# Decoder layer on one core: token sums held to blocks, norms one slot earlier, products and head transposes reordered

### Which function is being tuned?

```python
x = x + attn(layernorm(x))       # 16 heads of 32; q, k scaled to length 1; |i-j| <= 16 and even
x = x + xattn(layernorm(x), ctx) # q@Wq+bq, k@Wk+bk, v@Wv+bv; softmax(q k^T) v, one head of 512
gate = einsum('bsd,hd->bsh', layernorm(x), w_gate / 127)   # hidden 1536
up   = einsum('bsd,hd->bsh', layernorm(x), w_up / 127)
x = x + einsum('bsh,dh->bsd', silu(gate) * up, w_down / 127)
```

### What does the change do?

It has five parts. The token sums 0 to 3 run at blocks 45, 50, 54 and 58 and wait until TensorE has finished that many blocks; before, they stood at 45, 48, 52 and 55 in GpSimd's program and waited only for the last scores. The second half of the feed-forward statistics and the norms stand one slot earlier, with the load and the roots that belong to them. In the first sequence, product 2 stands ahead of the first heads on all three engines; the head transposes of the next sequence at slot 14 stand behind a value projection; the split of the output weights stands at slot 2 on ScalarE. TensorE runs seven multiplications, whose result nobody reads, ahead of its first transpose.

```diff
@@ -49,6 +49,7 @@
 UN = HG * ST
 LATE = (7, 15)
 NCHAIN = 11
+NWARM = 7
 NR = 4
 LEAD = 20
 SRING = 20
@@ -90,7 +91,7 @@
                 if not s:
                     yield ("ob",)
                 yield from (("kt", s, 2), ("qt", s, 2))
-            if n == 14 and more:
+            if n == 14 and s and more:
                 yield from (("kt", s + 1, 0), ("qt", s + 1, 0))
             if n == 12 and more:
                 yield ("len", s + 1, 0)
@@ -113,6 +114,8 @@
             else:
                 if more:
                     yield ("v", s + 1, 0, t)
+                if n == 14 and not s:
+                    yield from (("kt", s + 1, 0), ("qt", s + 1, 0))
                 for m in query_parts(s, n):
                     yield ("z", s - 1, m)
                 for j in context_parts(s, n):
@@ -688,9 +691,9 @@
             product_hi(1)
             act.wait_ge(consts, CONSTS)
             act.wait_ge(set_lo, VALUES)
+            product_hi(2)
             heads_hi(0, 0)
             heads_hi(0, 1)
-            product_hi(2)
             product_hi(3)
             exp(0, 0)
             for s in range(NS):
@@ -737,7 +740,7 @@
                             cross.act_ct(act, (n - FIRST + 2) // 2)
                         for j in context_parts(s, n):
                             cross.act_scores(act, j)
-                    if not s and n in (0, 3):
+                    if not s and n in (0, 2):
                         part_hi(WO if n else VALUES)
                     if n in (3, 4, 5, 6) and more:
                         norm1(s + 1, n - 3)
@@ -957,8 +960,8 @@
             product_lo(0)
             product_lo(1)
             dve.wait_ge(consts, CONSTS)
+            product_lo(2)
             heads_lo(0, 0)
-            product_lo(2)
             product_lo(3)
             for s in range(NS):
                 more = s + 1 < NS
@@ -1092,6 +1095,11 @@
                     last = PE.transpose(out[:, P * k:P * k + P], xn_of(norm)[:, P * k:P * k + P], ident[:])
                 last.then_inc(filled, 1)
 
+            def warm_up():
+
+                for _ in range(NWARM):
+                    PE.matmul(score[:, 3, 0:WIN], ident[:], band[:], start=True, stop=True)
+
             def project_qk(s, p, t):
                 out = take(("qk", s, p, t))
                 if p == 0:
@@ -1202,6 +1210,7 @@
                 last.then_inc(filled, 1)
 
             pe.wait_ge(consts, CONSTS)
+            warm_up()
             transposes("x", 0, 0)
             transposes("x", 0, 1)
             project_qk(0, 0, 0)
@@ -1220,9 +1229,9 @@
             product(0)
             project_v(0, 0, 3)
             product(1)
+            product(2)
             heads(0, 0)
             heads(0, 1)
-            product(2)
             product(3)
             pe.wait_ge(prod_lo, 2)
             scores(0, 0)
@@ -1264,6 +1273,8 @@
                     else:
                         if more:
                             project_v(s + 1, 0, t)
+                        if n == 14 and not s:
+                            heads(s + 1, 0)
                         for m in query_parts(s, n):
                             project_query(s - 1, m)
                         for j in context_parts(s, n):
@@ -1426,7 +1437,7 @@
     RESULT_AT = {CK * (g + 1) + 1 + t: ST * g + t for g in range(NS - 2) for t in range(ST)}
     RESULT_AT.update({CK * (NS - 1) + i: ST * (NS - 2) + t for t, i in enumerate((2, 4, 6, 9))})
     RESIDUAL_AT = {CK * (g + 1) - (7 if g < NS - 1 else 4) + t: ST * g + t for g in range(NS) for t in range(ST)}
-    TOKENS_AT = {45: 0, 48: 1, 52: 2, 55: 3}
+    TOKENS_AT = {45: 0, 50: 1, 54: 2, 58: 3}
 
     def accs(j):
 
@@ -1488,7 +1499,7 @@
                 for i in range(NXR):
                     sp.wait_ge(x2_stored[i], 16)
                 ffn.sync_x(sp, 0, 0)
-            if j == 2 * CK + 6:
+            if j == 2 * CK + 5:
                 for i in range(NXR):
                     sp.wait_ge(x2_stored[i], 32)
                 ffn.sync_x(sp, 0, 1)
@@ -1521,10 +1532,11 @@
                 ffn.pool_weights(pool, 0, j - 32)
             if 38 <= j < 42:
                 ffn.pool_weights(pool, 1, j - 38)
-            if j == 40:
+            if j == 39:
                 ffn.pool_roots(pool)
             if j in TOKENS_AT:
                 pool.wait_ge(sc_ready, NSL)
+                pool.wait_ge(block_done, j)
                 ffn.pool_tokens(pool, TOKENS_AT[j])
         ffn.pool_rest(pool)
 
@@ -1740,11 +1752,11 @@
             if j == 37:
                 ffn.dve_weights(dve, 0, 1)
                 ffn.dve_weights(dve, 0, 2)
-            if j in (36, 40):
-                ffn.dve_stats(dve, (j - 36) // 4)
-            if 41 <= j < 45:
-                ffn.dve_norm(dve, 2 * (j - 41))
-                ffn.dve_norm(dve, 2 * (j - 41) + 1)
+            if j in (36, 39):
+                ffn.dve_stats(dve, (j - 36) // 3)
+            if 40 <= j < 44:
+                ffn.dve_norm(dve, 2 * (j - 40))
+                ffn.dve_norm(dve, 2 * (j - 40) + 1)
             if j in WEIGHTS_AT:
                 ffn.dve_weights(dve, 1, WEIGHTS_AT[j])
         for d in range(DK):
```

### What does the profiler show before the change?

The page is one execution under the profiler, slowest core; times in us unless marked ns, Lnnn a source line. Parts: engine busy times, 40 slices in busy tenths (PEclk is TensorE's granted clock), DMA queues, the critical chain, the costliest instruction groups (busy, mean ns, idle before and its releaser), DMA issues.

```text
span 1191.5 us, 17227 instructions
## 1 busy us (share of the span) xinstructions
PE 1151.1 (97%) x6432; PEld 935.4 (79%) x6432; DVE 872.4 (73%) x1352; ACT 548.3 (46%) x862; POOL 431.7 (36%) x383
## 2 busy tenths in 40 slices
PE   7999999999989999999999997999999998999998
PEld 6777778777767888888888885878778887888886
DVE  6666675684684657876687798875899878888775
ACT  5354454455364345554445444554444445444431
POOL 1255765665753300200020034022445842444431
PEclk9899999999989999999999998999999999999999
DMA  8001010200133434333334332223311111511101
GB/s 292 9 28 45 10 63 1 80 37 23 50 111 130 166 132 142 115 101 142 121 125 149 116 121 73 80 80 123 124 54 54 54 53 63 170 53 53 53 18 71
DMA packets 53570, 103.88 MB, mean 87 GB/s; under 512 B 4848, under 2 KB 17136, under 8 KB 52464
## 3 DMA queue, kind: packets, MB, share of 16 engines
q1 hardware_dynamic: 53488, 102.78, 25.8%
HBM read 85.99 MB, written 16.78 MB: 86 GB/s over the span
## 4 chain that ended last, share of the span: by engine, by line
PE 81%; DVE 9%; ACT 4%; issue 3%; POOL 3%; ACTq 0%; DVEq 0%; POOLq 0%
PE work L189 15%; PE work L190 14%; PE work L191 14%; PE score L189 4%; PE score L190 4%; PE score L191 4%; PE score L2523 4%; PE score L2524 4%; PE score L2525 4%; PE score L1165 2%; PE work L2523 2%; PE work L2525 2%; PE work L2524 2%; PE score L1179 1%; PE work L1092 1%
## 5 line engine op out<-in xcount | busy, mean ns | idle before, releaser
L508 POOL TENSOR_TENSOR probs<-probs,band 128x544 f32<-128x544 f32 (+1 forms) x64 | 92.4, 1444 | 87.3 <-ACT probs L639 87.0
L2196 POOL TENSOR_TENSOR hid<-fg,hid 128x512 fp32r<-128x512 f32 x48 | 84.4, 1778 | 106.5 <-ACT hid L2263 106.5
L189 PE MATMUL score<-pt_h,cn_h 128*128 128x512 f32 x256 | 101.8, 398 | 9.5 <-DVE pt_l L1672 5.9
L1512 POOL TENSOR_TENSOR xr<-xr,bv_row 128x512 f32<-128x512 f32 x16 | 27.3, 1731 | 228.1 <-DMA xr<-x_scratch 228.1
L190 PE MATMUL score<-pt_l,cn_h 128*128 128x512 f32 x256 | 100.6, 393 | 0.0
L191 PE MATMUL score<-pt_h,cn_l 128*128 128x512 f32 x256 | 100.5, 393 | 0.0
L189 PE MATMUL work<-x_q_h,ct_h 128*128 128x512 f32 x256 | 100.3, 392 | 0.0
L191 PE MATMUL work<-x_q_h,ct_l 128*128 128x512 f32 x256 | 99.7, 389 | 0.0
L190 PE MATMUL work<-x_q_l,ct_h 128*128 128x512 f32 x256 | 99.7, 389 | 0.0
L2402 DVE SCALAR_TENSOR_TENSOR fx<-work,fx 128x512 f32<-128x512 f32 x96 | 65.7, 685 | 40.2 <-PE work L191 40.2
L189 PE MATMUL work<-wqkv_h,xt_h 128*128 128x512 f32 (+1 forms) x256 | 94.0, 367 | 0.0
(11 more groups left out here) (254 smaller groups left out, 3176.1 us busy)
## 6 DMA issues: line engine op xcount, KB each, us to landing
ct_raw<-in_ctx_t SPq DMA_DIRECT2D x32, 512.0 KB, 4.6
cn_raw<-in_ctx_n SPq DMA_DIRECT2D x32, 512.0 KB, 3.8
w_stage<-in_wg_t SPq DMA_DIRECT2D x12, 512.0 KB, 4.1
w_stage<-in_wu_t SPq DMA_DIRECT2D x12, 512.0 KB, 3.8
wd_raw<-in_wd_t SPq DMA_DIRECT2D x12, 512.0 KB, 3.7
x_in<-in_x SPq DMA_DIRECT2D x16, 256.0 KB, 2.8
xs<-in_x SPq DMA_DIRECT2D x4, 1024.0 KB, 5.2
x_scratch<-xs SPq DMA_DIRECT2D x4, 1024.0 KB, 4.7
```

The lines of the kernel that those rows point to most:

```text
L189: pe.matmul(out, hi_s, hi_m, start=first, stop=False)
L508: PL.tensor_tensor(probs[:, n % 2, :, 0:w], probs[:, n % 2, :, 0:w], band[:, c0:c0 + w].unsqueeze(1).to_broadcast([P, HPG, w]), ALU.mult). ...
L2196: PL.tensor_tensor(hid[:, q, 1, :], g[:, q, :], hid[:, q, 0, :].bitcast(F32), ALU.subtract).then_inc(hidl_done, 1)
```

### How fast was the old version?

| | before |
|---|---|
| time, median of 3 runs | 1195.3 us (1195.26 to 1195.37) |
| the profiled execution's own time | 1193.53 us |
| its span | 1191.5 us |
| mean granted TensorE clock | 0.991 |
| TensorE busy | 1151.1 us (97%) |
| VectorE busy | 872.4 us (73%) |
| ScalarE busy | 548.3 us (46%) |
| GpSimd busy | 431.7 us (36%) |
| chain that ended last | PE 81%, DVE 9%, ACT 4%, issue 3%, POOL 3% |

### Faster or slower?

The kernel needs nearly the same time, 0.25% less.

| | before | after |
|---|---|---|
| time, median of 20 runs each | 1194.24 us (1191.1 to 1195.51) | 1190.92 us (1188.86 to 1193.4) |
| ratio to the kernel before | | 0.9975, 95% interval 0.9968 to 0.9983 |
| span of the profiled execution | 1191.5 us | 1186.7 us |
| TensorE, VectorE, GpSimd busy | 1151.1, 872.4, 431.7 us | 1152.0, 874.3, 430.8 us |
| mean granted TensorE clock | 0.991 | 0.993 |

The change is 0.25% faster, 3.0 us (2.0 to 3.8) of 1194.24 us. The two profiled executions lie 4.8 us apart, so part of that gap is chance: single runs of one kernel spread over some 4 us. Blocks are counted by their first matmul.

What follows compares the result with a forecast made beforehand. TensorE was taken to set the pace nearly everywhere, so gains come only where it stands still. Terms -3.0 - 0.8 - 0.8 - 0.7 = -5.3 us gave 1190.0 us, range 1184.5 to 1195.0 us.

Steps and rivals of the forecast that it cites:

- holding the token sums: End of the third query group: sums 1 to 3 leave the path to group four's first block; net -3.0 us.
- The shorter half-clock stretch: Behind the wait ahead of group four's first block: TensorE's time at half clock shrinks, an estimated -0.8 us.
- into blocks where VectorE has slack: Group four, blocks 50, 54 and 58: sums 1 to 3 go where VectorE has slack, with no cost counted.
- the cross-attention part as a whole: Token sums' new blocks and waits with the earlier norms: 3.8 us faster than the kernel before.
- The norms one slot earlier: Within a saturated VectorE: nothing net for the move; sum 0 starting beside the shift chain gives back about 1.3 us.
- The first sequence: Waits for scaled queries and keys, 4.0 us in total: -0.8 us and -0.7 us, together 1.5 us faster.
- Product 2 ahead of the heads: First sequence: 12 matmuls, about 2.7 us, fill two of four waits but delay heads the first scores need; -0.8 us.
- The head transposes moved behind a value projection: First sequence: recover part of the other two waits for scaled queries and keys; -0.7 us.
- The idle multiplications: Start of the kernel: seven fall into a wait of 6.7 us for the first normalised tile; 0 us.
- The way to the other side: Group four: held sums make VectorE late, TensorE waits in three places and drops its clock; 1198.5 us; slower: 0.09.

Runs made afterwards that it cites:

- cross-attention part alone: Changed kernel with the first sequence's moves and idle multiplications undone, leaving the token sums' new blocks and waits and the earlier norms: 1192.78 us, ratio 0.9990 to the kernel before.
- first sequence alone: Changed kernel with token sums and norms as before, keeping the first sequence's moves and the idle multiplications: 1192.15 us, ratio 0.9989 to the kernel before.

### Why was the prediction right in its sign and off in its parts?

The forecast was 1190.0 us, 5.3 us under 1195.3 us; measured were 1190.92 us and a gain of 3.0 us (2.0 to 3.8). Faster was right and the range held the time. The gain was taken 2.3 us too large, nearly all of it from one step. That the time came within 0.9 us all the same is luck in part: the kernel before took 1194.24 us in the runs beside it, 1.1 us less than the forecast started from.

Below, the lead is the start of a TensorE instruction in the kernel before, less its start in the other kernel; what an edit wins or loses is how the lead grows or shrinks over a stretch. The shift chain is the row of small VectorE steps (`x_negm`, `x_shift`, `x_spread`) that turns the maxima of a query group's scores into the shift of its softmax.

**The main cause: holding the token sums.** With the sums at their old blocks, unheld, and everything else of the change in place, the kernel is only 0.2 us (-0.8 to 1.3) faster than before; with the hold it is 3.0 us faster. So the hold is worth 2.8 us within the change. Part of that is harm which the earlier norms do without it: with the norms at their old place, the kernel was 3.1 us (2.0 to 4.2) faster with the hold and 1.3 us (0.1 to 2.5) without, so there the hold is worth 1.8 us. The mechanism was forecast: four GpSimd sums, back to back, stretched VectorE's splits ahead of block 48 (0.68 us alone, 2.83 us beside a sum; 1.23 and 3.41 us for the context split), and TensorE waited 2.49 and 3.58 us. Held, the first wait is gone and the second is 1.50 us, which won 4.9 us; 1.4 us of it was lost again at the shift chain. So the stretch from the transposes of the maxima to block 48 fell from 21.2 to 17.8 us: 3.5 us, where the prediction had 4.3 us less 1.3 us for sum 0, 3.0 us. The shorter half-clock stretch behind it gave 0.7 us in the trace, where 0.8 us was forecast.

In this stretch the VectorE instructions with two inputs in SBUF grow, mostly up to the end of the GpSimd instruction beside them or shortly behind it, and so did a copy with one (0.43 us, and 2.53 us beside sum 3 with the sums not held). The x_s addition, with one input in PSUM, stays at 0.68 us. Where VectorE's went through at 0.69 us, at 723 us before, the sum took 3.31 us, against 2.40 to 2.82 us for the four held ones. The Trainium skill, page "SBUF — State Buffer", section "Who interferes with whom", says that a DVE instruction with two SBUF inputs contends with a GpSimd instruction that reads SBUF, calls the port pair that they share an exclusive lock, and says that the order of issue and not the shape of the operation decides who blocks. The trace agrees: 128x4 elements took 1.63 us beside sum 0 and 0.16 us without it.

**The step that failed: "into blocks where VectorE has slack".** The prediction moved sums 1 to 3 there and took the cost of each as nothing. That nearly held for sums 1 and 2: from block 49 to block 57 the lead fell by 0.3 us. With the cross-attention part alone it fell by 1.2 us there, 0.8 us of it in one wait of 0.50 us beside sum 1, which in that run met the split of the probabilities (2.83 us) and in the changed kernel an addition that TensorE did not wait for (2.25 us). It did not hold for sum 3 at block 58. There, GpSimd's four residual additions follow within half a microsecond, so that it is busy for 9 us nearly on end (773.3 to 782.8 us). VectorE's next two splits take 2.41 and 2.30 us, the one at 781.57 us takes 1.75 us as it did before, and TensorE waits 0.50 and 3.15 us ahead of blocks 59 and 60, where it waited 1.56 us before, ahead of block 60 alone. That gives back 2.4 of the 3.5 us. With sum 3 held to block 56 and nothing else changed, 1.4 us were lost there, so 1.0 us of the 2.4 us is due to its place right in front of the additions; why the rest stays is open. The prediction named VectorE's slack, and not what GpSimd has behind the sum. So the cross-attention part as a whole, forecast at 3.8 us, measured 1.2 us (-0.2 to 2.6) alone.

**The norms one slot earlier.** The prediction took the move itself as free and gave back 1.3 us because sum 0 would start beside the shift chain. That is what happened: the chain's first step grew from 0.16 to 1.63 us, and 1.4 us of lead was lost. With the norms put back the stretch took 16.8 and not 17.8 us, so the earlier norms cost 1.0 us net there; the time was the same, 0.9974 against 0.9975 of the kernel before. In the trace they are thus a cost and no gain. Without the hold, they hurt much more: the four sums then run beside the context split and the shift chain, TensorE waits 7.00 us and the stretch takes 24.8 us. The added wait acts on sum 0 too: it starts at 716.01 us, released by TensorE, and at 714.03 us without the hold.

**The first sequence, forecast at 1.5 us, measured alone 1.3 us (0.1 to 2.5).** The prediction let product 2 fill two of four waits for scaled queries and keys (1.5, 0.7, 1.4 and 0.4 us), and the moved head transposes recover part of the other two. Product 2 ahead of the heads gave 0.9 us in every trace, where 0.8 us was forecast, but it filled one wait and not two: that of 1.5 us went, and one of 0.7 us ahead of the first scores came. The other 0.7 us was right in size and laid to the wrong edit. The head transposes moved behind a value projection gave less than 0.1 us: waits of 1.4 and 0.4 us became waits of 0.6 and 1.2 us. The gain came between 60 and 86 us, where the split of the output weights (1.88 us on ScalarE) no longer stands in front of the norm that TensorE waited 1.2 us for, and the wait of 0.7 us for keys and queries went; a new wait of 1.2 us for the low part of those weights took part of it back. This edit was not run alone; its place in the trace is the evidence.

**The idle multiplications, forecast at nothing.** No steady effect shows. Without them the change was 1.2 us (0.0 to 2.4) faster than the kernel before, with them 3.0 us (2.0 to 3.8), and the intervals just overlap. In two of five traces with them the first projection ran at full clock (0.40 us for a matmul of 512 columns), in three it began at 1.2 GHz (0.63 us); in the three traces without them it began at 1.2 GHz. The lead at 38 us ranged over 2.1 us with them. An effect of some 1 us either way stays open.

The way to the other side that the prediction gave, with TensorE waiting in three places of group four and 1198.5 us, came true in one place: one stall of 3.15 us, at the sum that had company.

### What carries over to other kernels?

In these traces a GpSimd sum of 2.4 to 3.3 us with its inputs in SBUF was a window in which VectorE's instructions with two SBUF inputs mostly did not end. Place each such window by what VectorE must deliver in it and by what GpSimd does right before and behind it, not by VectorE's mean busy share: drawing four in a row apart gave 3.5 us (4.5 us with the norms at their old place), two of them then cost 0.3 us together in the changed kernel and 1.2 us in another, and one in front of four additions 2.4 us. And take the lead between two traces place by place before laying a gain to an edit; single executions here differed by some 4 us, most places by 0.1 us. Follow each place until the lead is steady again: the loss beside the additions looked like 0.8 us up to block 60 and was 1.4 us up to block 62.

### What did the runs show of the hardware that was not expected?

- The smallest VectorE instructions grew most in proportion. Beside the sums, 128x4 elements took 1.63, 1.58 and 2.26 us and not 0.16 or 0.17 us, and a copy that writes 128x512 took 2.53 us and not 0.43 us.
- The clock after the same wait differed from trace to trace. After waits of 3.15, 3.21, 3.20 and 3.16 us ahead of the same block 60, the changed kernel went on at full speed, the cross-attention part alone and the kernel without the idle multiplications lost 0.8 us each to a stretch at 1.2 GHz, and the kernel with the norms put back ran at 1.2 GHz for about 6 us and lost 2.1 us. The granted clock of that stretch by window (the third number from the end), first in the changed kernel:

```profile
785.00:790.00 5.00, 5.00 (x27) 4.05 (x25) 4.74 (x8) 3.40 (x6) 0.00 (x0) 1.00 0.02 5
```

in the cross-attention part alone:

```profile
785.00:790.00 5.00, 3.66 (x9) 2.95 (x10) 4.05 (x5) 3.14 (x5) 0.65 (x1) 0.66 0.17 58
```

and with the norms put back:

```profile
785.00:790.00 5.00, 5.00 (x13) 3.90 (x12) 4.64 (x7) 3.73 (x7) 0.00 (x0) 0.50 0.02 5
```

- At the start, the window's granted clock reads 1.00 in the kernel before and four other traces while the first projection's matmuls are at 0.63 us and not 0.40 us, so there the durations tell the clock and the column does not. Only in the run of the first sequence alone does the column fall with them (0.73 from 10 to 15 us).
- Behind the one-column matmuls at 49 to 55 us TensorE runs at 1.2 GHz for a while in every trace; in two of the eight (the first sequence alone, no idle multiplications) that lasted longer and cost 1.6 us against the kernel before, though neither edit touches that place and the others with the same instructions there lost nothing. Together with the waits above, this is why single profiles of these kernels differ by more than the edits do.
